# Parameter loads on another issuing engine, a reordered opening, and folds over two steps in a fused layer

**Profiler page.** How to read it: one execution, slowest core, us unless ns; L and a number is a source line. 1 busy time by engine, 2 the same in 40 slices (tenths; PEclk the granted TensorE clock), 3 DMA queues, 4 the chain that set the end, 5 groups by cost and what they waited for, 6 DMA issues and landing times.

```text
span 569.0 us, 8484 instructions
## 1 busy us (share of the span) xinstructions
PE 554.2 (97%) x3286; PEld 490.7 (86%) x3286; DVE 387.9 (68%) x611; ACT 292.0 (51%) x500; POOL 81.3 (14%) x139
## 2 busy tenths in 40 slices
PE   3999999999999999999989999999999999999998
PEld 2999888888888888888968899999999999999997
DVE  7997999999679999644478945545655445555322
ACT  3987367549336933364458944443544343544110
POOL 5884121221111132140100000000000000000000
PEclk9999999999999999999999999999999999999999
DMA  8941054333422358777464786646433455332311
GB/s 305 371 148 75 0 156 140 112 112 99 152 95 98 112 163 272 239 250 252 157 184 112 211 198 151 159 153 173 145 112 112 138 143 164 112 111 75 107 42 75
DMA packets 52359, 85.17 MB, mean 150 GB/s; under 512 B 5198, under 2 KB 38350, under 8 KB 52064
## 3 DMA queue, kind: packets, MB, share of 16 engines
q1 hardware_dynamic: 51984, 80.44, 46.4%
q0 software_dynamic: 336, 4.19, 2.2%
HBM read 42.67 MB, written 31.47 MB: 130 GB/s over the span
## 4 chain that ended last, share of the span: by engine, by line
PE 86%; DVE 9%; ACT 2%; DMA 1%; issue 1%; SPq 1%; DVEq 0%; ACTq 0%
PE acc L1425 21%; PE acc L1427 21%; PE acc L1426 21%; PE side L1450 4%; PE tp L1425 3%; PE tp L1427 3%; PE tp L1426 3%; PE tp L1402 3%; DMA w_nat<-in_L_attn_weight_dram 1%; PE side L1547 1%; PE acc L1646 1%; PE side L1534 1%; DVE d_lo L1003 1%; DVE right L1108 1%; DVE rtmp L1108 1%
## 5 line engine op out<-in xcount | busy, mean ns | idle before, releaser
L1425 PE MATMUL acc<-w_hi,d_hi 128*128 128x512 f32 (+3 forms) x672 | 247.5, 368 | 0.2
L1427 PE MATMUL acc<-w_hi,d_lo 128*128 128x512 f32 (+3 forms) x672 | 241.2, 359 | 0.0
L1426 PE MATMUL acc<-w_lo,d_hi 128*128 128x512 f32 (+3 forms) x672 | 240.7, 358 | 0.0
L1427 PEld LDWEIGHTS acc<-w_hi,d_lo 128*128 128x128 f32 x672 | 126.3, 188 | 18.7
L1425 PEld LDWEIGHTS acc<-w_hi,d_hi 128*128 128x128 f32 x672 | 126.6, 188 | 11.4 <-DVE d_lo L1003 1.1
L1426 PEld LDWEIGHTS acc<-w_lo,d_hi 128*128 128x128 f32 x672 | 126.6, 188 | 10.2
L1026 DVE STREAM_TRANSPOSE dT<-q_t 128x1024 f32<-128x1024 f32 x20 | 45.9, 2297 | 10.4 <-DMA q_t<-d_t 10.0
L619 POOL TENSOR_TENSOR ltmp<-c_im,lead 128x1024 f32<-128x1024 f32 x15 | 31.5, 2101 | 147.0 <-DVE left L1132 106.9
L784 ACT ACTIVATE kst<-side 128x512 f32<-128x512 f32 x32 | 18.9, 598 | 55.3 <-PE side L1450 55.2
L742 ACT ACTIVATE d_t<-h_t,sc 128x1024 f32<-128x1024 f32 x20 | 24.9, 1243 | 39.6 <-DVE sc L1051 39.5
L1425 PE MATMUL tp<-w_hi,d_hi 128*128 128x256 f32 x160 | 45.0, 282 | 0.0
(11 more groups left out here) (197 smaller groups left out, 808.9 us busy)
## 6 DMA issues: line engine op xcount, KB each, us to landing
q_t<-d_t SPq DMA_DIRECT2D x80, 128.0 KB, 3.4
out_dram<-h_t SPq DMA_DIRECT2D x19, 512.0 KB, 3.8
taps<-kst SPq DMA_DIRECT2D x16, 512.0 KB, 4.1
h_t<-taps SPq DMA_DIRECT2D x16, 512.0 KB, 3.3
mid_x<-h_t SPq DMA_DIRECT2D x16, 512.0 KB, 3.9
h_t<-mid_x SPq DMA_DIRECT2D x16, 512.0 KB, 4.7
m_nat<-in_L_attn_mask_dram SPq DMA_DIRECT2D x8, 512.0 KB, 7.7
w_nat<-in_L_attn_weight_dram SPq DMA_DIRECT2D x8, 512.0 KB, 6.7
```

What stands on the lines that cost most here:

```text
L1425: mm(dst, l_hi, r_hi, start=start, stop=False)
L1426: mm(dst, l_hi, r_lo, start=False, stop=False)
L1427: return mm(dst, l_lo, r_hi, start=False, stop=stop)
```

**Starting point.**

- median of 3 runs: 571.77 us (570.61 to 572.21)
- the profiled execution: 570.8 us, its span 569.0 us
- TensorE (PE) busy: 554.2 us, 97% of the span
- VectorE (DVE) busy: 387.9 us, 68%
- ScalarE (ACT) busy: 292.0 us, 51%
- GpSimd (POOL) busy: 81.3 us, 14%
- granted TensorE clock: 1.00

**Computes.**

```python
h = s4d_kernel(log_dt, C=x, B, inv_A_real, A_imag, 1024)  # (16, 128, 1024), from 64 complex modes
h = concatenate([h, txt], axis=1)                         # (16, 160, 1024); txt is (16, 32, 1024)
# weight (1024, 1024) and mask (1024, 1024): a 32 x 32 block counts if its mask has a non-zero sum
h = h + einsum('bsk,nk->bsn', layernorm(h), weight * elem_mask)
n = layernorm(h)
# per batch b: LoRA of rank 32, chosen by gate; and one LoRA shared by all
h = h + n @ kernel + bias + (n @ A_eff[b].T) @ B_eff[b].T + (n @ A_shared.T) @ B_shared.T
```

**Change tried.** ScalarE issues the three loads of `par` (the S4D parameters), ahead of its other work; SyncE's first issue is then the first text tile. The loads, the ScalarE, VectorE and TensorE work of the opening are put in another order: the load of `B`, the second text tile and mask 4 go ahead of weight 2; `mean(0)` and `mean(1)` go ahead; VectorE splits weight 1 before it masks weight 2; TensorE transposes weight 1 before block sum 2 and does the quarters in other halves. Between the stages the copy of `as_raw` is put behind the second `down_out` and that of the bias behind the fourth; folds 0 to 5 come one per step of k in g = T1-3, and folds 6 and 7 in the first two steps of g = T1-2. VectorE does `newton(T1)` after the sixth fold, and ScalarE starts `weight_hi(0)` when the columns it reads are folded, ahead of `normal(T1)`.

```diff
-            sp.dma_start(par[:, 0, 0:N], A_imag).then_inc(par_in, 16)
-            sp.dma_start(par[:, 1, 0:N], inv_A_real).then_inc(par_in, 16)
-            sp.dma_start(par[:, 1, N:XW], log_dt.rearrange("(h o) -> h o", o=1)).then_inc(par_in, 16)
             nat1(0)
...
             load_w(1)
+            sp.dma_start(b_nat[:, :, :], B).then_inc(b_in, 16)
             load_m(2)
+            nat1(1)
             load_m(3)
-            nat1(1)
+            load_m(4)
             load_w(2)
             load_w(3)
-            load_m(4)
+            load_w(4)
             load_m(5)
-            load_w(4)
             load_w(5)
...
             load_m(7)
-            sp.dma_start(b_nat[:, :, :], B).then_inc(b_in, 16)
             load_w(6)
...
         def _(act):
+            act.dma_start(par[:, 1, N:XW], log_dt.rearrange("(h o) -> h o", o=1)).then_inc(par_in, 16)
+            act.dma_start(par[:, 1, 0:N], inv_A_real).then_inc(par_in, 16)
+            act.dma_start(par[:, 0, 0:N], A_imag).then_inc(par_in, 16)
             S = nc.scalar
...
+            mean(0)
             hi_tile1(0)
...
             hi_weight(0)
+            mean(1)
+            hi_weight(1)
             act.wait_ge(turn1_ok, 1)
...
             S.activation(par[:, 3, 0:N], par[:, 4, 0:N], ACT.Sin, scale=TWO_PI / 2).then_inc(sin1_ok, 1)
-            hi_weight(1)
-            mean(0)
             hi_tile1(1)
             center(2)
-            spread(0)
-            center(3)
             modes_out(0, 4, 0)
             hi_weight(2)
+            center(3)
+            center(4)
             hi_weight(3)
-            center(4)
-            mean(1)
+            spread(0)
+            spread(1)
             hi_weight(4)
             center(5)
-            spread(1)
             center(6)
             hi_weight(5)
-            hi_weight(6)
             center(7)
...
             root(1)
+            hi_weight(6)
             hi_weight(7)
...
-            def shared_hi2():
+            def shared_a():
                 act.wait_ge(as_in, 48)
...
                              ACT.Copy).then_inc(ashi_ok, 1)
+            def bias_hi():
                 act.wait_ge(bias_in, 16)
...
                     act.wait_ge(w2_in, 64)
-                    act.wait_ge(fd_ev, 2 * KC)
                     act.wait_ge(bi_out, 32)
                     act.wait_ge(bg_ps, UPS)
+                act.wait_ge(fd_ev, 2 * (j + 1) if n < 2 else 2 * KC)
                 if j == 0:
...
                     stats(g)
+                    weight_hi(0)
                     normal(T1)
-                    weight_hi(0)
                     weight_hi(1)
...
                 if g == T1 - 4:
-                    shared_hi2()
                     for j in range(KC):
                         down_out(j)
+                        if j == 1:
+                            shared_a()
+                        if j == 3:
+                            bias_hi()
                 if g == T1 - 3:
...
             mask_sums(2)
+            lo_weight(0)
             mask_sums(3)
-            lo_weight(0)
+            lo_weight(1)
             mask_weight(2)
-            lo_weight(1)
             mask_sums(4)
+            lo_tile1(1)
             mask_weight(3)
-            mask_sums(5)
-            lo_tile1(1)
             mask_weight(4)
             lo_weight(2)
+            mask_sums(5)
+            lo_weight(3)
             mask_sums(6)
-            lo_weight(3)
             mask_weight(5)
...
             mask_weight(6)
-            dve.wait_ge(den_ok, 1)
-            V.reciprocal(A(14), A(14)).then_inc(recip_ok, 1)
             lo_weight(4)
...
             lo_weight(5)
+            dve.wait_ge(den_ok, 1)
+            V.reciprocal(A(14), A(14)).then_inc(recip_ok, 1)
+            turns(0)
             lo_weight(6)
-            turns(0)
+            newton(0)
             lo_weight(7)
-            newton(0)
             c_out(0)
...
                     up_lo(3)
-                    for j in range(1, KC):
+                    for j in range(1, 6):
                         split_fold(j)
+                    newton(T1)
                 if g == T1 - 2:
+                    split_fold(6)
                     refine(g - 1)
-                    newton(T1)
+                    split_fold(7)
                     newton(g)
...
             weight_tile(0)
+            weight_tile(1)
             block_sums(2)
-            weight_tile(1)
             tile_transposes(1)
...
             quarter(0, 0, first)
-            block_sums(4)
             pe.wait_ge(m03_ok, 1)
             mode_transposes(0, 4)
+            block_sums(4)
             weight_tile(2)
+            quarter(1, 0, first)
             quarter(0, 0, second)
+            weight_tile(3)
+            weight_tile(4)
             block_sums(5)
-            weight_tile(3)
-            quarter(1, 0)
+            quarter(1, 0, second)
+            quarter(1, 1, first)
             block_sums(6)
-            weight_tile(4)
-            quarter(1, 1, first)
             quarter(0, 1, first)
+            block_sums(7)
             weight_tile(5)
-            block_sums(7)
+            quarter(1, 1, second)
             quarter(0, 1, second)
             weight_tile(6)
-            quarter(1, 1, second)
-            quarter(1, 2)
+            quarter(1, 2, first)
             weight_tile(7)
-            quarter(0, 2)
-            quarter(0, 3, range(2))
+            quarter(0, 2, first)
+            quarter(1, 2, second)
+            quarter(0, 2, second)
+            quarter(0, 3, first)
             pe.wait_ge(m45_ok, 1)
             mode_transposes(4, 2)
-            quarter(0, 3, range(2, KC // 2))
             c_transposes(0)
...
             c_transposes(2)
+            quarter(1, 3, first)
+            c_transposes(3)
+            c_transposes(4)
             tile_transposes(2)
-            c_transposes(3)
-            quarter(1, 3, first)
-            c_transposes(4)
             c_transposes(5)
...
                             b_gating(k)
-                        for j in {2: (0,), 3: (1,), 4: (2,), 5: (3,), 6: (4, 5), 7: (6, 7)}.get(k, ()):
-                            fold(j)
+                        if k >= 2:
+                            fold(k - 2)
                     elif g == T1 - 2:
+                        if k < 2:
+                            fold(6 + k)
                         if k == 4:
```

**Estimate beforehand.** TensorE, busy for 97% of the span, was taken to bound the kernel, so only shortening its waits pays: 571.8 - 1.3 (opening) - 2.3 (folds) = 568.2 us, range 566.3 to 570.8 us.

**Outcome.** Run time stayed within half a per cent, up by 0.15%.

| | before | after |
|---|---|---|
| median of 20 runs each | 570.78 us | 571.97 us (571.71 to 572.17) |
| ratio after / before | | 1.0015, 95% interval 1.0009 to 1.0022 |
| span of the profiled execution | 569.0 us | 570.1 us |
| TensorE busy | 554.2 us | 552.2 us |

The time forecast was 568.2 us. The change moved two stretches by several us each, one up and one down, and they nearly cancel.

The account below looks back on a forecast made before the run.

Parts of the forecast that it names:

- 1.3 us off the opening: Before the first product: VectorE splits weight 1 without masking weight 2 (1.21 us) first, so products start 1.3 us earlier.
- 2.3 us off the stretch between the stages: From 285 to 300 us: one fold per step of k gives VectorE time for its additions, saving 2.3 us.
- The step that failed: At the start: earlier transfers, by at most 1.4 us, alone bring the mask sum forward a few tenths of a us.
- The strongest counter-case: Late parameters and starved weights cost the opening 4 to 5 us, folds give 2.3: 574 us; slower by over 0.3%, chance 0.07.
- The counter-case's second half: In the opening: two middle loads waiting for a mask sum in SyncE's queue starve the second pair of weights; no separate size.
- the second failed step: After the first product: TensorE stays nearly full behind the earlier start, so the 1.3 us from the new order is kept.
- The folds and the transition: Before the second stage: 2.3 us saved at the folds; ScalarE starts scale and first weight columns sooner, second stage not late.

**Why the prediction was wrong, and where it was right.**

**The main cause: the parameters landed 5 us late.** The change took 571.97 us against 570.78. The forecast took 1.3 us off the opening and 2.3 us off the stretch between the stages, where the second stage's weights are put together. The step that failed: for the opening it held that moving the three small loads of S4D parameters to ScalarE could only bring the other loads forward ("the earlier transfers alone bring it a few tenths of a us"). The sum left the parameters' landing where it was and gave no reason. The three issues do happen at the same moments as before, but SyncE now issues the 512 KB text, mask and weight loads at the same time, and the small loads no longer stand ahead of them: they took 4.7 to 7.2 us to land instead of 1.8 to 2.1, and VectorE, which must compute on them before its first mask sum, began at 8.86 us instead of 3.73. Most of these 5.1 us went through the whole opening: the first result of the first stage, where VectorE adds a finished product to its row tile, came at 53.32 us instead of 48.68, 4.6 us later.

The runs show it from both sides. With only these three loads moved in the kernel before, it took 575.43 us against 570.77, 4.7 us more; with the three loads put back in the changed kernel and all else kept, it took 568.29 us instead of 571.97. With the loads still issued by ScalarE but the large ones held until they had landed, they took 1.8 to 2.0 us and one run took 569.34 us. So it is not the issuing engine but what is in flight beside them.

How small loads can be stretched so: in the changed kernel the trace has 432 transfer records on ScalarE's queue, on average 27 for each of the 16 transfer engines: 256 of 256 bytes, which take 18 ns, and 176 of 4 bytes. They start from 2.8 to 8.4 us, and in the same stretch 437 records of 4 KB start on SyncE's queue, which take 159 ns: about one large for each small one. With the large loads held the same small records start from 1.7 to 3.3 us. If each small record costs the wait for one large one, 27 of them take 27 x (159 + 18) ns = 4.8 us, an estimate from these durations, near the 5.6 us seen. The Trainium skill says of the sharing ("DMA: Bandwidth & Descriptors", section "Queues, rings and completion order") that each transfer engine goes round between the queues that have work for it, and drains a whole packet, typically 9 to 17 descriptors, from one before it switches. The trace agrees in the count, 432 small records beside 437 large ones; it does not name the engine of a record, so whether they took turns singly or in groups is not shown. The same page (section "Issuing engines are not separate DMA queues") says that issuing from several engines saves only the time of the issue itself; here that was 1.38 us of SyncE, and it brought the first transposes of the text tile from 5.80 to 5.20 us, to no use.

**The strongest counter-case was this one, and its chance was set too low.** The prediction named late parameters as the way to the other side, with the opening losing 4 to 5 us; it lost 4.6. It gave "slower" 7%. Its total, 574 us, was not reached: it started from 571.8 us, the median of three runs, where the 20 runs gave 570.78, and the stretch between the stages won 3.4 us and not 2.3. So the opening went as in that case, and the time still came out within 0.3% of the kernel before. What could have raised that chance stood in the profile before: VectorE had been free for only 0.15 us ahead of the first mask sum, so any delay of the parameters would pass straight on. The counter-case's second half, mask 4 waiting in SyncE's queue and starving the second pair of weights, is not where the loss came from: with the parameters early and mask 4 in the same place the kernel took 568.29 us.

**The order of the opening: the start moved as forecast, the gain did not stay.** This is the second failed step. The prediction took 1.3 us for splitting weight 1 ahead of masking weight 2, and assumed that TensorE would stay nearly full behind it. With the new order alone, the first product did come 1.13 us sooner after the second mask sum, but the kernel took 571.50 us against 571.21, ratio 1.0003 (0.9994 to 1.0012). The masking of weight 2 went from 16.98 to 18.83 us (0.65 of it because the second mask sum was that much later), and TensorE waited for that weight: from 20 to 30 us it did 81 matmuls instead of 89 and was idle for 0.52 us. The weight loads beside the matmuls show the rest: 0.5 us of waiting for weight 2, 0.4 for a mask sum and 0.4 for a copy by GpSimd, 1.3 us together, about the 1.1 us won at the start. In the kernel before TensorE had run without a gap from its first product to 50 us, and VectorE was full from 20 to 30 us; here the reordering of a full engine only chose who waits.

**The folds and the transition: right in size, with one gain left out.** 2.3 us were forecast for the folds (the products of the shared LoRA's factors that VectorE adds to the second stage's weights). Between VectorE's additions of the finished products to row tiles 15 and 18, 3.4 us were won, in the changed kernel and in the run with the opening of before alike. Of these, 2.4 us lie between tiles 16 and 18, where the folds are, and the waits of the weight loads for VectorE's addition of a fold fell from 3.7 to 1.2 us. The other 1.0 us, between tiles 15 and 16, is a wait that the prediction did not count: TensorE's first gated products had stood behind ScalarE's copies of the shared LoRA and the bias, and the change moved these behind the second and the fourth step. The two parts are told apart by milestones and waits, and were not run singly. ScalarE no longer sat idle from 295 to 300 us (3.99 us busy), and the second stage was not late.

With the parameters left on SyncE the kernel takes 568.29 us, almost the 568.2 us forecast, but that is luck. The forecast took 3.6 us off 571.8 us. The kernel before took 570.78 us over 20 runs, 1.0 us less, so the gain is 2.5 us: 3.4 us won between the stages, and an opening whose first result came 0.8 us later in the profiled execution, where the forecast had it 1.3 us earlier.

**What to carry to other kernels.**

Before moving a small load to another queue to free an issuer, ask what will then be in flight beside it: issued ahead of the large loads it landed here in about 2 us, issued from another queue at the same moment as they were in up to 7. A load that the first busy engine waits for belongs ahead of the large ones, in the same queue (568.29 us here), or the large ones wait for it (569.34 us, one run); 1.4 us of issue time were a cheap price. And bringing one product forward on an engine that is full behind it is worth only what the whole queue of work gains: read the windows behind the start, not the start.

**What the runs showed that was not expected.**

Transfer records of at most 18 ns, on average 27 per transfer engine, took 5.6 us to be started beside the large loads, and 1.5 us without them. And the landing of the second mask moved by about 1 us between two executions with the same loads ahead of it: VectorE's sum of it began at 8.62 us in the kernel before and at 9.74 us in the one with the same opening. The cause was not looked for. A difference of 1 us in an opening, read from one trace each, is not yet an effect.
